# Moving the norm behind the first experts into the second attention's pipeline, with gathers in place of a scatter-add

## The diff under test

The first experts' tiles are stored in slot order to a DRAM tensor `ffn_y` by SP; there is no scatter-add and there are no accumulators in that layer, and the slot of each token's two results is kept in `place`. The separate norm stage is gone. Each sequence's norm is an "entry" in the second attention's step list, 46 to 32 steps ahead of that sequence: SP loads its normalized rows, POOL gathers the two expert results of each of 4 tiles (in three groups, the last into the buffers of the first), DVE adds and normalizes, POOL adds beta, DVE adds to `hid`. The attention weights are loaded before the experts and split in 12 parts between tiles 10 to 22 of the expert loop. The number of slot tiles is 71 in place of 72, in both layers.

```diff
-SLOT_TILES = 2 * BATCH * TILES + EXPERTS
+SLOT_TILES = 2 * BATCH * TILES + EXPERTS - 1
...
-def second_attention(nc, hid, const, w):
+def second_attention(nc, hid, const, w, scratch):
...
-    first, last = -20, max(filled_at) + 2
+    first, last = -46, max(filled_at) + 2
...
+        z, got = sb("c_z", [P, T, DIM]), sb("c_got", [P, 6, DIM])
+        parts = ((0, range(0, T), 0), (1, range(0, 2), T), (1, range(2, T), 0))
+        src, results, place, gathered = scratch["src"], scratch["results"], scratch["place"], scratch["gathered"]
+        stats2, mv2, rstd2 = sb("c_stats2", [P, T, 6]), sb("c_mv2", [P, T, 2]), sb("c_rstd2", [P, T])
...
                 def moments(q):
+                    dve.wait_ge(s["hid_done"], q + 1)
...
+                def entry_moments(q):
+                    dve.wait_ge(s["entered"], 16 * (q + 1))
+                    for i, (k, ts, at) in enumerate(parts):
+                        n = len(ts)
+                        dve.wait_ge(gathered[i], 16 * n * (q + 1))
+                        if i == 1:
+                            dve.wait_ge(s["added"], 3 * q + 1)
+                        rows = z[:, ts.start:ts.stop, :]
+                        nc.vector.tensor_tensor(rows, rows, got[:, at:at + n, :], ALU.add).then_inc(s["added"], 1)
+                    dve.wait_ge(s["added"], 3 * q + 3)
+                    for t in range(T):
+                        nc.vector.bn_stats(stats2[:, t, :], z[:, t, :]).then_inc(s["stats2_done"], 1)
+                    for t in range(T):
+                        dve.wait_ge(s["stats2_done"], q * T + t + 1)
+                        nc.vector.bn_aggr(mv2[:, t, :], stats2[:, t, :]).then_inc(s["moments2_done"], 1)
+
+                def entry_norm(q):
+                    dve.wait_ge(s["rstd2_done"], 2 * q + 2)
+                    dve.wait_ge(s["moments2_done"], T * (q + 1))
+                    for t in range(T):
+                        nc.vector.tensor_scalar(z[:, t, :], z[:, t, :], mv2[:, t, 0:1], rstd2[:, t:t + 1],
+                                                ALU.subtract, ALU.mult).then_inc(s["normed2"], 1)
+                    dve.wait_ge(s["normed2"], T * (q + 1))
+                    nc.vector.tensor_tensor(z[:, :, :], z[:, :, :],
+                                            w["gamma"][:, :].unsqueeze(1).broadcast_to([P, T, DIM]), ALU.mult
+                                            ).then_inc(s["scaled2"], 1)
+
+                def entry_residual(q):
+                    dve.wait_ge(s["shifted2"], q + 1)
+                    rows = hid[:, q * T:(q + 1) * T, :]
+                    nc.vector.tensor_tensor(rows, z[:, :, :], rows, ALU.add).then_inc(s["hid_done"], 1)
+
                 for n in range(first, last):
                     if 0 <= n + AHEAD < N:
                         row_max(n + AHEAD)
+                    if (q := seq_at(n, -38)) is not None:
+                        entry_moments(q)
+                    if (q := seq_at(n, -35)) is not None:
+                        entry_norm(q)
+                    if (q := seq_at(n, -32)) is not None:
+                        entry_residual(q)
...
+                def entry_rstd(q):
+                    pool.wait_ge(s["moments2_done"], T * (q + 1))
+                    nc.gpsimd.tensor_scalar(rstd2[:, :], mv2[:, :, 1], LN_EPS, None, ALU.add
+                                            ).then_inc(s["rstd2_done"], 1)
+                    pool.wait_ge(s["rstd2_done"], 2 * q + 1)
+                    nc.gpsimd.tensor_tensor(rstd2[:, :], rstd2[:, :], const["neg_half"][:, 0:T], ALU.pow
+                                            ).then_inc(s["rstd2_done"], 1)
+
+                def entry_shift(q):
+                    pool.wait_ge(s["scaled2"], q + 1)
+                    nc.gpsimd.tensor_tensor(z[:, :, :], z[:, :, :],
+                                            w["beta"][:, :].unsqueeze(1).broadcast_to([P, T, DIM]), ALU.add
+                                            ).then_inc(s["shifted2"], 1)
+
+                def gather(q, i):
+                    k, ts, at = parts[i]
+                    if i == 2:
+                        pool.wait_ge(s["added"], 3 * q + 1)
+                    elif q:
+                        pool.wait_ge(s["added"], 3 * q)
+                    for t in ts:
+                        nc.gpsimd.indirect_dma_start(
+                            got[:, at + t - ts.start, :], None, results,
+                            bass.IndirectOffsetOnAxis(ap=place[:, k, q * T + t:q * T + t + 1], axis=0),
+                        ).then_inc(gathered[i], 16)
+
                 for n in range(first, last):
                     if 0 <= n < N and n % T:
                         add_probs(n // T, n % T)
+                    for i in range(3):
+                        if (q := seq_at(n, -46 + 2 * i)) is not None:
+                            gather(q, i)
+                    if (q := seq_at(n, -37)) is not None:
+                        entry_rstd(q)
+                    if (q := seq_at(n, -34)) is not None:
+                        entry_shift(q)
...
+                def enter(q):
+                    if q:
+                        sp.wait_ge(s["hid_done"], q)
+                    sp.dma_start(z[:, :, :], src[0:BATCH * SEQ, 0:DIM].rearrange("(t p) c -> p t c", p=P)[
+                        :, q * T:(q + 1) * T, :]).then_inc(s["entered"], 16)
+
                 for n in range(first, last):
+                    if (q := seq_at(n, -46)) is not None:
+                        enter(q)
...
+                if first_layer:
+                    chain(nc.vector.tensor_copy(scratch["place"][:, :, :], slotf[:, :, :]))
...
+            if not first_layer:
+                with nc.Block() as block:
+                    @block.sync
+                    def _(sp):
+                        for q in range(BATCH):
+                            part = slice(q * TILES, (q + 1) * TILES)
+                            sp.dma_start(acc[0:ALL * P, :].rearrange("(t p) c -> p t c", p=P)[:, part, :],
+                                         hid[:, part, :]).then_inc(kept, 16)
+            assign(nc, const, tag, first_layer, logits, xn_all, order, owner, scratch)
             with nc.Block() as block:
                 @block.sync
                 def _(sp):
-                    for q in range(BATCH):
-                        part = slice(q * TILES, (q + 1) * TILES)
-                        sp.dma_start(acc[0:ALL * P, :].rearrange("(t p) c -> p t c", p=P)[:, part, :],
-                                     xn_all[:, part, 0:DIM] if first_layer else hid[:, part, :]
-                                     ).then_inc(kept, 16)
-                    if first_layer:
-                        sp.dma_start(accs[1][0:ALL * P, :].rearrange("(t p) c -> p t c", p=P),
-                                     const["zeros"][:, 0:DIM].unsqueeze(1).broadcast_to([P, ALL, DIM])
-                                     ).then_inc(kept, 16)
-            assign(nc, const, tag, first_layer, logits, xn_all, order, owner, (src, zeroed, rows_sent))
-            with nc.Block() as block:
-                @block.sync
-                def _(sp):
-                    sp.wait_ge(kept, 16 * (BATCH * (layer + 1) + 1))
+                    if not first_layer:
+                        sp.wait_ge(kept, 16 * BATCH)
                     sp.wait_ge(rows_sent, 16 * BATCH * (layer + 1))
-                    sp.wait_ge(zeroed, 48)
+                    sp.wait_ge(zeroed, 32)
...
                     def scatter(j):
                         pool.wait_ge(s["y_done"], j + 1)
-                        if j >= TURNS:
-                            landed(pool, j - TURNS)
+                        if j:
+                            landed(pool, j - 1)
                         nc.gpsimd.indirect_dma_start(
-                            accs[j % TURNS], bass.IndirectOffsetOnAxis(ap=order[:, j:j + 1], axis=0),
-                            y[:, j % 3, :], None, compute_op=ALU.add).then_inc(sent[j % TURNS], 16)
+                            acc, bass.IndirectOffsetOnAxis(ap=order[:, j:j + 1], axis=0),
+                            y[:, j % 3, :], None, compute_op=ALU.add).then_inc(sent, 16)
 
                     for j in range(-AHEAD, J):
                         if j + AHEAD < J:
                             gather(j + AHEAD)
-                        if j >= 0:
+                        if j >= 0 and not first_layer:
                             scatter(j)
-                    for j in range(J - TURNS, J):
-                        landed(pool, j)
+                    if not first_layer:
+                        landed(pool, J - 1)
+
+                @block.sync
+                def _(sp):
+                    def store(j):
+                        sp.wait_ge(s["y_done"], j + 1)
+                        sp.dma_start(results[j * P:(j + 1) * P, :], y[:, j % 3, :]).then_inc(stored[j % 3], 16)
+
+                    if first_layer:
+                        for j in range(J):
+                            store(j)
```

(225 more changed lines are left out.)

17 lines of the change are left out of this document (removed).

## The program it belongs to

```python
h = tok(x)                                            # (8, 512, 192)
h = h + attn0(layernorm(h))
xn = layernorm(h)                                     # route: 2 of 8 experts per token, weights w_e
moe = sum(w_e * (gelu(xn @ down[e] + b[e]) @ up[e]) for e in top2)
h = h + layernorm(xn + moe) * gamma + beta            # "second norm"
h = h + attn1(layernorm(h))                           # 12 heads of 64, softmax, weight per head
h = h + experts1(layernorm(h))                        # 8 experts, width 768
```

## The kernel as it stood

| what | us |
|---|---|
| median of 3 runs | 2430.72 |
| the profiled execution, its own time | 2431.05 |
| its span in the trace | 2429.2 |
| first scatter-add of the first experts issued | 719.9 |
| last scatter-add of the first experts issued | 940.6 |
| first statistics of the second attention | 1044.9 |
| PE busy over the span | 1895.6 (78%) |
| DVE, ACT, POOL busy | 1339.1, 759.1, 1046.1 |

### Profiler output for the unedited kernel

The page is one execution under the profiler, slowest core; times in us unless marked ns, Lnnn a source line. Parts: engine busy times, 40 slices in busy tenths (PEclk is TensorE's granted clock), DMA queues, the critical chain, the costliest instruction groups (busy, mean ns, idle before and its releaser), DMA issues. The chain is left out here.

```text
span 2429.2 us, 32725 instructions
## 1 busy us (share of the span) xinstructions
PE 1895.6 (78%) x10372; PEld 1321.2 (54%) x10372; DVE 1339.1 (55%) x3163; ACT 759.1 (31%) x1437; POOL 1046.1 (43%) x755
## 2 busy tenths in 40 slices
PE   0488888894377773059999999999994748999995
PEld 0366676662265552035555555555552646777774
DVE  4455555543454444657777777777774263444442
ACT  0044444452112221124454444444441002222221
POOL 6332222201058885336546545455442024444442
PEclk9899999996659997579999999999997559999998
DMA  3112111111414445200000000000003121222222
GB/s 94 39 41 50 44 40 41 41 27 64 146 30 64 63 64 134 54 1 1 1 1 1 1 1 1 1 1 1 1 1 142 67 91 35 37 37 39 39 37 70
DMA packets 78395, 99.90 MB, mean 41 GB/s; under 512 B 12105, under 2 KB 64142, under 8 KB 77071
## 3 DMA queue, kind: packets, MB, share of 16 engines
q1 hardware_dynamic: 48284, 65.89, 9.3%
q0 software_dynamic: 29184, 31.77, 8.2%
q10 hardware_dynamic: 768, 0.20, 0.0%
HBM read 48.24 MB, written 33.46 MB: 34 GB/s over the span
## 5 line engine op out<-in xcount | busy, mean ns | idle before, releaser
L1429 POOL DMA_INDIRECT ffn_acc<-ffn_y,ffn_order x144 | 228.6, 1588 | 229.0 <-ACT ffn_y L1513 199.2
L738 DVE TENSOR_REDUCE c_nmax<-c_scores 128x2 f32<-128x1024 f32 x192 | 233.7, 1217 | 123.5 <-PE c_scores L985 122.2
L304 DVE CUSTOM_DVE_ANT_0 a_junk<-a_scores,attn0.causal_wide 128x128 f32<-128x128 f32 (+3 forms) x384 | 181.0, 488 | 191.9 <-PE a_scores L576 191.0
L864 ACT ACTIVATE c_probs<-c_turned 128x1024 f32<-128x1024 f32 x192 | 197.0, 1026 | 248.8 <-PE c_turned L999 248.8
L843 POOL TENSOR_TENSOR c_sums<-c_sums,c_probs 128x1024 f32<-128x1024 f32 x96 | 228.6, 2381 | 86.6 <-ACT c_probs L864 80.2
L843 POOL TENSOR_TENSOR c_sums<-c_probs 128x1024 f32<-128x1024 f32 x48 | 114.4, 2384 | 269.2 <-ACT c_probs L864 269.2
L428 ACT ACTIVATE a_probs<-a_turned 128x512 f32<-128x512 f32 (+3 forms) x384 | 162.8, 441 | 209.1 <-PE a_turned L590 203.5
L1449 DVE COPY ffn_mxTa<-ffn_mxT_ps 128x128 f32<-128x128 f32 x144 | 42.0, 292 | 287.4 <-PE ffn_mxT_ps L1532 287.4
L764 DVE RECIPROCAL c_den<-c_den 128x128 f32<-128x128 f32 x192 | 179.8, 941 | 12.1 <-ACT c_den L902 11.9
L1023 PE MATMUL c_y_ps<-c_probs,c_v 128*64 128x512 f32 x768 | 183.5, 598 | 0.2 <-ACT c_y L904 0.2
L1420 POOL DMA_INDIRECT ffn_x<-ffn_src,ffn_order x144 | 142.1, 986 | 60.5 <-PE ffn_mxT_ps L1532 34.1
(11 more groups left out here) (289 smaller groups left out, 4228.3 us busy)
## 6 DMA issues: line engine op xcount, KB each, us to landing
ffn_src<-ffn_xn_all SPq DMA_DIRECT2D x16, 392.0 KB, 5.7
a_k_stack<-a_hi SPq DMA_DIRECT2D x48, 128.0 KB, 3.1
a_q_stack<-a_hi SPq DMA_DIRECT2D x96, 64.0 KB, 2.6
ffn1.up<-in_L_up SPq DMA_DIRECT2D x1, 4608.0 KB, 27.9
a_k_stack<-a_lo SPq DMA_DIRECT2D x24, 128.0 KB, 3.1
a_q_stack<-a_lo SPq DMA_DIRECT2D x48, 64.0 KB, 2.2
ffn_acc<-ffn_xn_all SPq DMA_DIRECT2D x8, 384.0 KB, 4.6
ffn_acc<-zeros SPq DMA_DIRECT2D x1, 3072.0 KB, 13.4
```

The lines of the kernel that those rows point to most:

```text
L304: nc.vector.tensor_tensor_reduce(junk[:, m % 2, 0:(q + 1) * P], rows_ps[:, m % 2, 0:(q + 1) * P], w["causal_wide"][:, (T - 1 - q) * P:T * ...
L738: nc.vector.tensor_reduce(nmax[:, u % 2, t:t + T + 1:T], rows_ps[:, :, :], AX, ALU.max).then_inc(s["max_done"], 1)
L864: nc.scalar.activation(probs[:, u % 2, j, :, :], cols_ps[:, :, :], ACT.Exp, scale=D1 ** -0.5).then_inc(s["exp_done"], 1)
L1429: nc.gpsimd.indirect_dma_start(accs[j % TURNS], bass.IndirectOffsetOnAxis(ap=order[:, j:j + 1], axis=0), y[:, j % 3, :], None, compute_op= ...
```

## Expected

It took the scatter-add's landing to pace the first experts' loop, and PE to be busy 711.65 of 740 us in the attention. 2430.7 - 40 - 70 - 6 + 35 gave about 2350 us, range 2315 to 2385.

## On the chip

Run time stayed within half a per cent, up by 0.49%.

The kernel with the change takes 2441.32 us (median of 5 runs, 2440.82 to 2441.89) against 2429.85 us before (median of 5 runs, 2426.32 to 2430.98): a ratio of 1.0049, 95% interval 1.0034 to 1.0064. It is slower by about half a per cent. The profiled execution has a span of 2440.0 us against 2429.2 us.

A forecast was written before the change was run, and what follows sets the result against it.

The forecast's parts named there:

- The first experts' loop, without the scatter-add, saves 45 us and gives 5 us back.: First experts' loop: 71 tiles at about 2.5 us instead of 3.2 save 45 us; weight parts overfilling DVE return 5: minus 40.
- The time from the loop to the attention shrinks by 70 us.: Between loop and attention: separate norm and weight preparation go, only the first entries, 45 to 50 us, stay: minus 70.
- One tile less saves 6 us.: Wide experts' stage: one tile less, estimated from 420 us for nearly 72 tiles, is worth 6 us.
- The entries cost PE 5 to 6 us each, 35 us in all.: Second attention: POOL's third gathers wait for DVE's addition, sums and row maxima come late; six entries stall PE: plus 35.
- DVE waiting for the gathers to land: Second attention's entries: DVE waits for the gathers' landing with row maxima behind it; part of the plus 35 us.
- It ends slower if the entries block POOL and DVE so long that PE loses 18 us or more at all eight.: Second attention: blocking in program order costs PE over 140 us, ending at about 2455 us; slower given 0.03.
- the rival: Second attention: entries' own work, 54 us more on DVE and 74 on POOL, costs PE in any order; no chance given.

## Review

### Why the prediction was wrong

The main cause of the measured outcome: each of the six entries (one sequence's norm each, spread over steps of the attention) that run inside the attention's pipeline stops PE, because POOL, working through its queue in order, waits up to 17.6 us before the third gather group for an addition that DVE makes four steps later, and the sums that PE needs stand behind it. PE waited 94.0 us for sums and 26.7 us for row maxima and then ran the same matmuls 26.5 us slower; the attention grew by 147.1 us, more than the 136.3 us saved elsewhere. With only that addition made four steps earlier, the wait for sums was 2.9 us and the kernel took 2381.7 us, a ratio of 0.981 to the kernel before the change.

Point by point:

- *The first experts' loop, without the scatter-add, saves 45 us and gives 5 us back.* Right in kind, undersized. The loop's end came 59.7 us earlier, 6.7 us of it because it began earlier. Tiles ran at 2.2 us, not 2.5 us; in the first 20 us of the old loop, from which 2.5 us were read, PE was busy only 18.1 us. The 12 tiles that carry a part of the weight split took 3.12 us each, so DVE was indeed overfilled there, by 11 us where 5 us were forecast.
- *The time from the loop to the attention shrinks by 70 us.* Right: 141.4 us became 70.9 us.
- *One tile less saves 6 us.* Right: 6.1 us from the last scores to the end.
- *The entries cost PE 5 to 6 us each, 35 us in all.* This is the step that failed. The main mechanism, POOL standing before the third gathers with its sums behind them, was named correctly; the term was mis-sized by a factor of four: 147.1 us over six entries are 24.5 us each. Three things were missing.
  - The wait for the sums alone was 15.7 us per entry, where 5 to 6 us were forecast for all of PE's stall, without a list of what stands between DVE's addition and PE's restart. Steps are counted from a sequence's own start. An entry begins 46 steps ahead and a sequence has 24, so POOL's step -42 of one sequence is step -18 of the one before, in which POOL also normalizes that sequence: 8.4 us more in the queue. With that normalization put ahead of the gathers, the wait was 7.3 us and the kernel took 2394.0 us, so without it the forecast was nearly right for this wait.
  - DVE's normalization of an entry had no price in the forecast. Beside POOL's sums (2.4 us each) its four instructions took 5.73 us instead of 1.5 us, and the next row maxima came late: 4.5 us of PE's time per entry. Moved by one step, to where POOL has no sum, all took 372 to 381 ns, PE's wait for row maxima fell from 26.7 to 2.1 us and the kernel took 2404.5 us. The forecast had the row maxima late for another reason, DVE waiting for the gathers to land; that wait was still there, and with it PE waited only those 2.1 us for row maxima.
  - The clock. The profile shows the granted clock at 0.60 of full speed in a stretch of 16 us in which PE was busy 0.39 us, and at 0.64 in the next 6 us, all of them busy, before it is back at 1.00: PE spends the time behind a hole partly at the lower of its two levels, 1.2 GHz in place of 2.4. Four matmuls of the sums took 1.97 us right behind such a hole and 1.08 us elsewhere. The 26.5 us of extra busy time are counted from the profile; no run took the clock alone.
- *It ends slower if the entries block POOL and DVE so long that PE loses 18 us or more at all eight.* In kind this is what happened, at six entries with 24.5 us. It was given a chance of 0.03; what was not counted is the rest of the queue behind the blocked instruction.

That an entry's work as such is the cost, the rival, does not hold for most of the loss: with all of it in place and only the order changed (the first addition four steps earlier and DVE's normalization one step earlier) the kernel took 2357.6 us. But the order isn't all either. In that kernel's profiled execution, which at 2365.7 us was the slowest of four, the attention was still 71 us longer than before the change (828.1 us from first to last turned scores): 43.6 us of that are idle time, mostly waits for row maxima, and the rest is in slower matmuls. DVE's additions, which had no sum of POOL beside them in the change as it was, then took 45 us instead of 12.5 us. That such additions are held up by the sums is shown by the run with POOL's normalization put ahead of the gathers: there DVE's work stayed as it was, sums came to lie beside one addition of each entry, and it took 3.4 us instead of 0.56 us, while batch statistics beside a sum kept 0.35 us. That the late additions are what delays the remaining row maxima is read from the order of DVE's queue; no run took them away.

The trace of the kernel before had the price already. One of the 32 subtract-and-multiply instructions of its separate norm stage took 1.86 us, beside a POOL addition, the other 31 at most 0.40 us; and the attention's multiplications into `c_yT` took 1.76 us on average beside POOL's sums and 0.69 us when the last of them ran with none:

```profile
L1633 DVE TENSOR_SCALAR ffn_z<-ffn_z,ffn_mv,ffn_rstd x32: 345/373/1860, 958.5 to 1002.9; 128x192 f32<-128x192 f32 x32
```

```profile
L772 DVE TENSOR_TENSOR c_yT<-c_y,c_den 128x512 f32<-128x512 f32 x47 | 82.8, 1762 | 1.6
```

The Trainium skill's page "SBUF — State Buffer", section "SBUF: two separate sides", says that VectorE and GpSimd share one pair of ports under an exclusive lock, held for a whole instruction by whichever starts first: a VectorE instruction in a two-port mode, or one with two SBUF inputs against a GpSimd instruction that reads SBUF, stands until the GpSimd instruction ahead of it has ended. The traces agree: a subtract-and-multiply took 3.0 us where a sum of 2.4 us ran and 0.37 us where none did, and with the first addition made early the 768-wide additions, which have both inputs in SBUF, took 3.7 us on average instead of 0.95 us. Whether the subtract-and-multiply ran in a two-port mode no trace shows.

### What to carry to other kernels

Before work is put into a pipeline whose engines run in program order, write down what each engine has in the very step that waits, the pipeline's own work for the neighbouring sequences included: whatever stands behind the wait in that queue is paid for as well. A wait that points at a later step of another engine (step -42 for step -38 here) holds the waiting engine for the distance between them, 17.6 us here; make the other engine's part earlier, or put what others need ahead of the wait. And price a VectorE instruction by what GpSimd does beside it, not by its duration alone: the trace before the change can hold both durations.

### What the runs showed of the hardware that was not expected

A DVE subtract-and-multiply of 0.37 us took up to 3.0 us beside POOL: a cast of 0.64 us and a sum of 2.4 us that followed it at once both went by before it ended. In the same way a 768-wide addition of 0.95 us took 3.4 us in most entries of the kernel with the early addition, starting near the end of one POOL addition and ending 0.8 us after the next, and 3.7 us on average; while batch statistics over the same buffer kept 0.35 us beside a sum. And a hole of 4.5 us on PE was followed by slow matmuls too: a 512-wide matmul 1.3 us after PE's restart took 0.63 us, and the same matmul of the next group 0.39 us, 3.6 us later.
